# Attention's value products as 64-key halves with 96 query columns, in new engine orders

### Which function is being tuned?

```python
def attn_layer(x, Wqkv, qs, ksc, Wo):
    q, k, v = jnp.split(x @ Wqkv, 3, -1)          # 3 x 1024, as 16 heads of 64
    q, k = l2norm(q) * qs, l2norm(k) * ksc
    q = q * cos * scale + rotate_half(q) * sin * scale
    k = k * cos / scale + rotate_half(k) * sin / scale
    out = local_attention(q, k, v)
    return out @ Wo

def local_attention(q, k, v):                      # nw = 8 windows of w = 32
    bk2, bv2 = look(bk), look(bv)                  # window before and own window: 64 keys
    mask = (it < jb) | (it > jb + w) | (jb == -1)
    sim = jnp.einsum('bhwie,bhwje->bhwij', bq, bk2) * QK_SCALE
    attn = jax.nn.softmax(jnp.where(mask, -max, sim), -1)
    return jnp.einsum('bhwij,bhwje->bhwie', attn, bv2)

def ffn_layer(x, g, bln, W1, b1, W2, b2):
    a, gate = jnp.split(layernorm(x) * g + bln @ W1 + b1, 2, -1)
    return a * gelu(gate) @ W2 + b2

for i in range(6):
    x = attn_layer(shift_tokens(x), ...) + x
    x = ffn_layer(shift_tokens(x), ...) + x
```

### What does the change do?

The probabilities now go into `PW`, which has for each half of 64 keys (`block`, 0 to 3) three columns of 32 queries: the even window of the half, the odd one, and the window after it. A value product takes one half: 64 rows of V and of `PW`, 64 columns of V, and 96 query columns (64 for the last half). So four products can lie in the array at once, two by rows and two by columns. Halves that share output columns go to different phases: first halves 0, 2 with 1, 3 into the two banks, then 1, 3 with 0, 2. The two banks of `TQ` become one tensor, emptied by one instruction of 1024 columns, twice a block instead of four times with 512. V has three buffers instead of two. The chunks of the projection come in another order, and the `step` of every engine is reordered (of ScalarE it is not shown; its evacuations follow the new order of the products).

```diff
-CHUNKS = [(0, 0), (0, 1), (0, 2), (0, 3), (1, 0), (0, 4), (0, 5), (1, 4), (1, 1), (1, 5), (1, 2), (1, 3)]
+CHUNKS = [(0, 0), (0, 1), (0, 2), (0, 3), (0, 4), (0, 5), (1, 0), (1, 1), (1, 4), (1, 5), (1, 2), (1, 3)]
 ROPES = [c for c in CHUNKS if c[1] < 4]
 T1S = 12
 T2S = 6
-TURNS = (0, 1, 0, 1, 0, 1, 1, 0)
+BLOCKS = [((0, 2), (1, 3)), ((1, 3), (0, 2))]
...
-        V = sb("V", [P, 2, TILES, INNER])
+        V = sb("V", [P, 3, TILES, INNER])
...
-        BAND = [sb("BAND0", [P, NWT + 1, HEADS, WIN]), sb("BAND1", [P, NWT, HEADS, WIN])]
+        PW = sb("PW", [P, TILES, 3, HEADS, WIN])
...
-        TQ = [bank(f"TQ{i}", [P, CH]) for i in range(2)]
+        TQ = bank("TQ", [P, 2, CH])
...
-            def band(t, half, w, kt, v, column):
-                sp.dma_start(BAND[kt][WIN * v:WIN * v + WIN, column, :, :],
-                             PT[WIN * w:WIN * w + WIN, t, half, :, :]).then_inc(band_in[t], 16)
...
                 for w in range(NWT):
-                    band(t, 1, w, t, w, w)
+                    place(t, 1, w, t, w, w % 2)
                 for w in range(1, NWT):
-                    band(t, 0, w, t, w - 1, w)
+                    place(t, 0, w, t, w - 1, 1 if w % 2 else 2)
...
             def step(n):
                 turn_y(n)
-                qkv(n - 1, 11)
                 project(n - 3)
                 qkv(n, 0)
-                qkv(n, 1)
                 shifted(n - 3)
                 ffn_out_mm(n - 4)
                 turn(n - 1, 0)
+                qkv(n, 1)
                 turn(n - 1, 1)
+                turn(n - 1, 2)
                 qkv(n, 2)
-                turn(n - 1, 2)
                 turn(n - 1, 3)
                 qkv(n, 3)
                 turn(n - 1, 4)
+                turn(n - 1, 5)
                 sims(n - 1, 0)
-                turn(n - 1, 5)
-                attend(n - 2, 0)
+                attend(n - 2, 0, 0)
+                turn_xn(n - 3)
+                attend(n - 2, 0, 1)
+                qkv(n, 4)
+                qkv(n, 5)
                 turn(n - 1, 6)
-                qkv(n, 4)
                 turn(n - 1, 7)
-                attend(n - 2, 1)
+                qkv(n, 6)
                 sims(n - 1, 1)
-                turn_xn(n - 3)
-                attend(n - 2, 2)
-                attend(n - 2, 3)
-                qkv(n, 5)
-                qkv(n, 6)
-                ffn_in_mm(n - 3, 0)
                 qkv(n, 7)
                 qkv(n, 8)
+                attend(n - 2, 1, 0)
+                ffn_in_mm(n - 3, 0)
                 ffn_in_mm(n - 3, 1)
-                ffn_in_mm(n - 3, 2)
+                attend(n - 2, 1, 1)
                 qkv(n, 9)
                 qkv(n, 10)
+                ffn_in_mm(n - 3, 2)
+                qkv(n, 11)
...
-            def attend(m, k):
-                if not live(m):
-                    return
-                if k == 0:
-                    pe.wait_ge(band_in[0], 16 * 7 * (m + 1))
-                    pe.wait_ge(band_in[1], 16 * 8 * (m + 1))
+            def attend(m, r, phase):
+                if not live(m):
+                    return
+                if phase:
+                    pe.wait_ge(at_mm, 2 * m + r + 1)
+                elif r == 0:
+                    pe.wait_ge(pw_in[0], 16 * 7 * (m + 1))
+                    pe.wait_ge(pw_in[1], 16 * 8 * (m + 1))
                     pe.wait_ge(v_evac, 4 * m + 4)
-                    either(pe, (m + 1, tq_evac, 8 * (m + 1) + 5), (m - 1, ot_evac, 4 * m - 1))
-                elif k == 1:
-                    either(pe, (m + 1, tq_evac, 8 * (m + 1) + 7), (m - 1, ot_evac, 4 * m))
-                elif k == 2:
-                    either(pe, (m + 1, tq_evac, 8 * (m + 1) + 8), (m, ot_evac, 4 * m + 1))
+                    either(pe, (m + 1, tq_evac, 8 * (m + 1) + 6), (m - 1, ot_evac, 2 * m))
                 else:
-                    pe.wait_ge(ot_evac, 4 * m + 2)
-                for j in range(2):
-                    blk = 2 * k + j
-                    for a in range(2):
-                        h = 2 * blk + a
-                        i = a * BLK + blk
-                        o = TQ[k % 2][DH * a:DH * a + DH, j * SEQ:(j + 1) * SEQ]
-                        mm(o[:, P:SEQ].rearrange("p (w q) -> p w q", q=WIN), V[:, m % 2, 1, h * DH:(h + 1) * DH],
-                           BAND[1][:, :, i, :], start=True, stop=False, skip_group_check=True)
-                        last = mm(o[:, 0:P + WIN].rearrange("p (w q) -> p w q", q=WIN),
-                                  V[:, m % 2, 0, h * DH:(h + 1) * DH], BAND[0][:, :, i, :],
-                                  start=False, stop=True, skip_group_check=True)
-                last.then_inc(ot_mm, 1)
+                    either(pe, (m + 1, tq_evac, 8 * (m + 1) + 8), (m, ot_evac, 2 * m + 1))
+
+                for p in range(2):
+                    for k in range(2):
+                        for b in range(2):
+                            block = BLOCKS[phase][b][k]
+                            t, rows = block // 2, slice(block % 2 * DH, block % 2 * DH + DH)
+                            columns = 3 if block < 3 else 2
+                            for a in range(2):
+                                blk = 4 * r + 2 * b + p
+                                h, i = 2 * blk + a, a * BLK + blk
+                                c = p * SEQ + 2 * WIN * block
+                                o = TQ[DH * a:DH * a + DH, b, c:c + columns * WIN]
+                                last = mm(o.rearrange("p (w q) -> p w q", q=WIN), V[rows, m % 3, t, h * DH:(h + 1) * DH],
+                                          PW[rows, t, 0:columns, i, :], start=(phase + p + k == 0), stop=(phase == 1),
+                                          skip_group_check=True)
+                last.then_inc((at_mm, ot_mm)[phase], 1)
 
             def project(m):
                 if not live(m):
                     return
-                pe.wait_ge(ot_evac, 4 * m + 4)
+                pe.wait_ge(ot_evac, 2 * m + 2)
...
-            def evac_o(m, k):
-                if not live(m):
-                    return
-                act.wait_ge(ot_mm, 4 * m + k + 1)
-                f(OTS[:, 2 * k:2 * k + 2, :], TQ[k % 2][:, :].rearrange("p (k n) -> p k n", k=2),
-                  ACT.Copy).then_inc(ot_evac, 1)
+            def evac_o(m, r):
+                if not live(m):
+                    return
+                act.wait_ge(ot_mm, 2 * m + r + 1)
+                f(OTS[:, 4 * r:4 * r + 4, :].rearrange("p k n -> p (k n)"),
+                  TQ[:, :, :].rearrange("p b n -> p (b n)"), ACT.Copy).then_inc(ot_evac, 1)
...
             def step(n):
-                inverse_norms(n - 1)
-                add_heads(n - 3)
                 turned(n - 2, 1)
                 rope(n, 0)
                 rope(n, 1)
                 squares_sum(n, 0)
-                squares_sum(n, 1)
+                stats(n - 3)
+                add_ffn(n - 4)
                 rope(n, 2)
-                stats(n - 3)
                 rope(n, 3)
-                add_ffn(n - 4)
                 maxima(n - 1, 0)
                 shifts(n - 1, 0)
+                squares_sum(n, 1)
                 squares_sum(n, 2)
+                squares_sum(n, 3)
                 rope(n, 4)
                 maxima(n - 1, 1)
                 shifts(n - 1, 1)
+                rope(n, 5)
                 sums(n - 1, 0)
+                squares_sum(n, 4)
                 inverse_sums(n - 1, 0)
+                gated(n - 3, 0)
+                gated(n - 3, 1)
                 sums(n - 1, 1)
-                squares_sum(n, 3)
-                squares_sum(n, 4)
-                gated(n - 3, 0)
                 inverse_sums(n - 1, 1)
-                rope(n, 5)
-                gated(n - 3, 1)
                 gated(n - 3, 2)
                 squares_sum(n, 5)
-                turned(n - 1, 0)
                 squares_sum(n, 6)
                 squares_sum(n, 7)
                 rope(n, 6)
+                turned(n - 1, 0)
+                add_heads(n - 2)
+                inverse_norms(n)
                 rope(n, 7)
...
             def step(n):
-                scale(n - 1, 0)
-                scale(n - 1, 1)
-                scale(n - 1, 2)
-                scale(n - 1, 3)
-                scale(n - 1, 4)
-                scale(n - 1, 5)
-                add(n - 1, 7)
                 scale(n - 1, 6)
                 scale(n - 1, 7)
-                inverse_deviation(n - 3)
                 add(n, 0)
                 add(n, 1)
                 add(n, 2)
...
                 add(n, 4)
                 norm(n - 1, 0)
                 add(n, 5)
+                clamp(n)
                 norm(n - 1, 1)
-                clamp(n)
+                scale(n, 0)
+                scale(n, 1)
+                scale(n, 2)
+                scale(n, 3)
+                scale(n, 4)
+                scale(n, 5)
+                inverse_deviation(n - 2)
                 add(n, 6)
+                add(n, 7)
```

(80 more changed lines are left out.)

### What did one profiled run look like?

One profiled execution on the slowest core, in us unless ns is written; L12 is line 12 of the kernel. 1 busy time (PEld: TensorE's weight loads), 2 busy tenths in 40 slices (PEclk: granted clock), 3 DMA queues, 4 the chain that ended last, 5 costly groups with the idle time before them and its releaser, 6 DMA issues.

```text
span 1650.2 us, 51636 instructions
## 1 busy us (share of the span) xinstructions
PE 1546.2 (94%) x21440; PEld 1108.4 (67%) x21440; DVE 1357.2 (82%) x2253; ACT 1118.3 (68%) x1947; POOL 1138.4 (69%) x1115
## 2 busy tenths in 40 slices
PE   2679999999999999999999999999999999999985
PEld 2336677777767667776776776777677677777764
DVE  3688898888888889888988888888898888888862
ACT  2256776776777677677767767777776776777762
POOL 1268677768767767776776777677677667777750
PEclk9899999999999999999999999999999999999998
DMA  6001111112112111211211121121122111112111
GB/s 201 0 16 35 26 36 39 26 34 54 39 39 59 42 26 37 64 39 38 59 30 26 49 65 39 41 47 26 38 59 55 38 34 42 26 28 48 26 31 45
DMA packets 53216, 70.36 MB, mean 43 GB/s; under 512 B 14836, under 2 KB 25848, under 8 KB 52984
## 3 DMA queue, kind: packets, MB, share of 16 engines
q1 hardware_dynamic: 52984, 67.05, 16.4%
HBM read 18.77 MB, written 1.05 MB: 12 GB/s over the span
## 4 chain that ended last, share of the span: by engine, by line
PE 90%; issue 3%; DVE 3%; ACT 1%; POOL 1%; SPq 1%; DMA 0%; POOLq 0%; DVEq 0%; ACTq 0%
PE KB L430 30%; PE TQ L446 11%; PE M L502 10%; PE SP L463 8%; PE M L536 7%; PE TQ L487 7%; PE TQ L489 6%; PE M L550 4%; PE SP L456 3%; PE M L521 1%; POOL T L1015 1%; PE M L407 1%; PE SP L335 1%; PE M L512 1%; PE M L513 0%
## 5 line engine op out<-in xcount | busy, mean ns | idle before, releaser
L1004 POOL TENSOR_TENSOR T<-T 128x512 f32<-128x512 f32 x384 | 481.3, 1274 | 204.1 <-DVE T L853 204.0
L430 PE MATMUL KB<-Wqkv,YT 128*128 128x512 f32 x1152 | 568.8, 603 | 14.6 <-DVE T L853 7.8
L1015 POOL TENSOR_TENSOR T<-T,RN 128x512 f32<-128x512 f32 x384 | 388.4, 1043 | 18.0 <-DVE RN L824 18.0
L850 DVE TENSOR_TENSOR T<-KB,TA 128x512 f32<-128x512 f32 x384 | 262.0, 682 | 116.7 <-ACT SQ L704 110.2
L704 ACT ACTIVATE SQ<-KB 128x512 f32<-128x512 f32 x384 | 229.0, 596 | 147.6 <-PE KB L430 145.7
L430 PEld LDWEIGHTS KB<-Wqkv,YT 128*128 128x128 f32 x1152 | 196.6, 191 | 137.2 <-issue 84.8
L990 POOL TENSOR_TENSOR PB<-PB,RS 128x1024 f32<-128x1024 f32 x96 | 182.7, 1903 | 134.0 <-DVE RS L907 134.0
L853 DVE TENSOR_TENSOR T<-KB,TB 128x512 f32<-128x512 f32 x384 | 260.9, 679 | 0.0
L864 DVE TENSOR_REDUCE SSQ<-SQ 128x8 f32<-128x512 f32 x384 | 249.5, 670 | 4.7 <-ACT SQ L704 2.5
L446 PEld LDWEIGHTS TQ<-ident,T 128*128 128x128 f32 x1536 | 177.1, 141 | 100.5 <-issue 89.7
L681 ACT ACTIVATE QT<-TQ 128x512 f32<-128x512 f32 x192 | 109.6, 596 | 176.1 <-PE TQ L446 175.9
(11 more groups left out here) (82 smaller groups left out, 2028.5 us busy)
## 6 DMA issues: line engine op xcount, KB each, us to landing
BAND<-PT SPq DMA_DIRECT2D x720, 64.0 KB, 2.0
Wqkv<-in_L_ffn_Wqkv SPq DMA_DIRECT2D x18, 512.0 KB, 4.0
Wo<-in_L_ffn_Wo SPq DMA_DIRECT2D x6, 512.0 KB, 4.5
W<-in_L_ffn_W SPq DMA_DIRECT2D x6, 341.0 KB
W<-in_L_ffn_W SPq DMA_DIRECT2D x12, 64.0 KB
out<-Y SPq DMA_DIRECT2D x1, 768.0 KB, 4.2
out<-Y SPq DMA_DIRECT2D x1, 256.0 KB, 3.9
W<-in_L_ffn_W SPq DMA_DIRECT2D x6, 42.5 KB
```

The costliest lines, as they stand in the source:

```text
L430: mm(KB[(i + 1) % 2][:, :], YT[:, t * P:(t + 1) * P], Wqkv[:, layer(n) % 2, c * CH:(c + 1) * CH], start=True, stop=True).then_inc(chunk_mm, 1)
L850: tt(T1[:, (8 * n + i) % T1S, :].rearrange("p (k d) -> p k d", k=HPC), raw.rearrange("p (k d) -> p k d", k=HPC), wide(TA[:, layer(n):layer ...
L1004: tt(v, v, T2[:, (8 * n + i) % T2S, :], ALU.add).then_inc(added, 1)
L1015: tt(v, v, wide(r.rearrange("p (h a) -> p h a", a=1), 2, DH), ALU.mult).then_inc(qk_ready, 1)
```

### How fast was the old version?

| | before |
|---|---|
| median of 3 runs | 1650.7 us (1650.62 to 1652.69) |
| profiled execution, its own time | 1652.43 us |
| profiled execution, span | 1650.2 us |
| mean granted TensorE clock | 0.991 |
| busy: TensorE (products) | 1546.2 us, 94% |
| busy: VectorE | 1357.2 us, 82% |
| busy: ScalarE | 1118.3 us, 68% |
| busy: GpSimd | 1138.4 us, 69% |
| chain that ended last | PE 90%, issue 3%, DVE 3%, ACT 1%, POOL 1% |
| of it the value products (lines 487 and 489) | 7% and 6% |

### What did the forecast say?

The prediction took TensorE to bound the kernel. Value products shorter by 1.9 us a block gain 91 us over 48 blocks, less 10 us given back for the new orders: 1,570 us, between 1,535 and 1,615 us.

### Did it help?

The edit cost 7.7% of the run time.

The changed kernel takes 1778.4 us (median of 4 runs, 1764.4 to 1789.1), the kernel before beside it 1650.7 us (1649.9 to 1652.7): a ratio of 1.077, with a 95% interval from 1.068 to 1.085. It is slower by 128 us. The profiled execution took 1772.0 us by its own time, over a span of 1769.9 us.

A forecast was written before the change was run, and what follows sets the result against it.

The forecast's parts named there:

- I give back 10 us: Whole kernel: 10 us of the 91 us gain was taken off for waits the new engine orders might open.
- The gap of 0.84 us: TensorE's idle time before a turn of rows, 0.84 us, which the new orders might close.
- What bounds the kernel: TensorE: Where the change acts, TensorE was said to bound: busy 31.46 us of a 32.3 us block, VectorE 27.44 us.
- Shorter value products gain 1.9 us a block, from 4.6 to 2.7 us: Value products on TensorE were to shrink by 1.9 us a block, 91 us over 48 blocks.
- 1.68 ns a column: TensorE's assumed streaming time per column, from 0.86 us for a product over 512 columns.
- 3.5: Number of the array's four quadrants assumed at work at once in the new value products, giving 2.7 us a block.
- The strongest way to the other side: Value products overlap no better, plus TensorE waits for scaled rows: 1.1 us more a block, 1,703 us; slower had chance 0.06.

### Why was the prediction wrong?

The prediction said 1,570 us, faster; measured was 1778.4 us, slower by 7.7%. **The main cause is that TensorE waits for the 15 copies that bring the transposed probabilities to the value products, some 2 us in a block, and the wait lowers its clock.** With seven of the 15 copies left out and everything else as changed, the kernel took 1653.2 us, a ratio of 0.9997 to the kernel before: the whole loss was gone. With VectorE's first transposition put back to its old place alone, it took 1693.1 us.

- *"I give back 10 us" for the new orders.* This is the step that failed. The prediction looked for waits among the inverse norms, the scaling and the turns, and asked of VectorE only whether it had slack in total. It did not ask when the copies land. The new order transposes the first half after the last sums of squares and a rotary product, so the copies begin 4.0 us after TensorE turns (transposes) the next batch's rows instead of 1.3, while the products are put earlier, 13.8 instead of 14.6 us after it. The kernel before had 1.3 us of slack between the two, and 2.2 us of waiting came out. The trace of before held all these numbers but the new start. The gap of 0.84 us that the new orders might close was probably no matter of order either: it ended 1.5 us after a load of instructions, and all 16 such gaps between 400 and 1300 us of the kernel before ended 1.2 to 1.6 us after one.
- *What bounds the kernel: TensorE.* Right of the kernel before, and of the changed kernel no longer. There the block is set by a loop from a transposition through the copies, the value products, the feed-forward input, ScalarE's last squares and VectorE's last sums to the next transposition; the queue and the landing of the copies are 28% of the chain that ended last.
- *Shorter value products gain 1.9 us a block, from 4.6 to 2.7 us.* The mechanism held, but the term was too large. At full clock the four groups take 0.81 to 0.82 us each in the chain, 3.3 us in all. A group of 16 products streams 1,408 columns, 2.37 us at the 1.68 ns a column of the prediction, so 2.9 products run at once, not 3.5. The Trainium skill ("TensorE: Matmul & The Clock Gate", Measured speedup vs the span model) lists 3.07 times for four tiles by rows, of 32 rows with 512 columns. The 2.9 here is near that, for another packing: two tiles by rows and two by columns, with 64 to 96 columns.
- *What the products' neighbours lose* was in no term. Right behind small products, two chunks of the projection took 1.91 us instead of 1.72. That happened once a block before and four times with the new products, and cost 0.6 us of the 1.3 us saved. With seven copies left out, TensorE's busy time fell by 0.66 us a block, and 0.66 us of new idle time took that back: this is why even copies in time brought no gain. Of the new idle time 0.31 us is a wait for VectorE before the next rows are turned, the rest gaps that end shortly after instructions were loaded.
- *The clock* was in no term. After the 2.1 us of idle time, the products and chunks behind it ran mostly at 1.2 GHz. A block that kept the clock took 32.80 us, one that didn't 34.82 us. With 1.9 us of useless products in the wait, which kept the mean clock at 0.989, the kernel took 1741.0 us, 37 us less, though TensorE had more to do. TensorE was busy for 32.5 us in the mean in the 21 of 32 blocks with the lower clock and for 30.7 us in the others; from this some 55 us of the 128 are estimated for 48 blocks. The wait that starts it is the copies'.
- *The strongest way to the other side* was named with quadrants that don't overlap and waits for scaled rows, 1,703 us. The direction came true by another path: the quadrants did overlap, and the rows came in time.

Open is why full-array products take longer behind small ones, and by what way the loading of instructions holds TensorE: the gaps and the loads coincide, but neither was tried by itself. Moving the third part of the feed-forward input forward as well, with the same seven copies left out, removed one new wait and brought another: 1674.3 us against 1653.2.

### What carries over to other kernels?

Before an order is changed, list for each product what brings its operands, with the time at which the last of it lands and the time at which the product wants it; the slack between them (here 1.3 us) is what a reorder may spend. A shorter consumer that is also moved forward lowers nothing if its operands come through a serial queue whose start was moved back. An estimate of a gain on the bounding engine should also carry what the engine's neighbours in the list lose: here 0.6 us of the 1.3 us a block that the products saved.

### What did the runs show of the hardware?

- A copy in the queue of SyncE costs 0.63 us of issue (0.59 + 0.04), one after another, so the 15 copies of 64 KB of a block took 9.4 us. In 15 of 26 blocks of the changed kernel one copy took 1.1 to 1.9 us instead, and the 15 up to 10.75 us. A copy lands 2.0 us after its issue in the median; single ones took up to 4.1 us in the kernel before. The Trainium skill ("DMA: Bandwidth & Descriptors", Anatomy of one DMA) gives a fixed cost of about 2.0 us for the GpSimd path; the 2.0 us from issue to landing here is of the same size on SyncE's queue.
- An idle stretch of 2.1 us in a TensorE that is otherwise 99% busy was followed by 5.6 us at granted clocks of 0.77 and 0.62. In the next block, with a wait of 2.24 us, TensorE's work took 1.66 us longer than where the clock stayed at 1.00. The length of the wait alone does not decide: one of 1.76 us was followed by the low clock, and after one of 2.92 us the clock stayed at 1.00. What decides was not tried.
- TensorE's gaps that no semaphore explains ended 1.2 to 1.6 us after a 16 KB packet of the instruction queue, in all 16 cases over 0.3 us of the kernel before and all 23 of the run with seven copies left out (400 to 1300 us).
- Products of the full array right behind products of 64 rows took 1.91 us for four instructions of 512 columns, against 1.72 us elsewhere.
